# Window attention with depthwise convolutions: V laid out block by block, the convolution written contiguously to PSUM

**Profiler page.** The page is one execution under the profiler, slowest core; times in us unless marked ns, Lnnn a source line. Parts: engine busy times, 40 slices in busy tenths (PEclk is TensorE's granted clock), DMA queues, the critical chain, the costliest instruction groups (busy, mean ns, idle before and its releaser), DMA issues.

```text
span 635.0 us, 26356 instructions; the slowest of 8 cores (623.0 to 635.0 us)
## 1 busy us (share of the span) xinstructions
PE 544.1 (86%) x12117; PEld 414.4 (65%) x12117; DVE 351.8 (55%) x542; ACT 278.3 (44%) x419; POOL 303.3 (48%) x203
## 2 busy tenths in 40 slices
PE   0789999899799999998899999899899999995453
PEld 0556767678667767788566777688577777783221
DVE  8786777642376666623556667413657766332321
ACT  2765666531375644512564455312565553115000
POOL 8344344424557666316476664315577563147000
PEclk9989999898999999999999999798999999897767
DMA  7932232212389999520799999420698976213569
GB/s 182 295 39 39 36 37 38 43 27 36 43 128 161 156 151 129 94 45 2 116 131 163 151 150 147 64 36 2 110 178 122 118 111 78 53 35 67 117 117 167
DMA packets 229885, 62.15 MB, mean 98 GB/s; under 512 B 225424, under 2 KB 229136, under 8 KB 229520
## 3 DMA queue, kind: packets, MB, share of 16 engines
q1 hardware_dynamic: 229776, 60.47, 61.7%
HBM read 14.05 MB, written 12.85 MB: 42 GB/s over the span
## 4 chain that ended last, share of the span: by engine, by line
PE 76%; DVE 7%; DMA 5%; SPq 5%; issue 3%; ACT 3%; POOL 0%; ACTq 0%; DVEq 0%; POOLq 0%
PE ps L492 20%; PE ps L548 15%; PE ps L578 14%; PE ps L505 12%; PE ps L597 10%; DMA O<-vc 4%; PE ps L521 3%; SPq L312 3%; ACT vc L717 2%; DVE bna L808 2%; DVE O L871 1%; SPq L317 1%; DMA PT<-ph 1%; PE ps L463 1%; ACT xf L678 1%
## 5 line engine op out<-in xcount | busy, mean ns | idle before, releaser
L492 PE MATMUL ps<-xn,wqk 128*128 128x392 f16 x768 | 147.0, 340 | 9.6 <-DVE taps L898 3.8
L492 PEld LDWEIGHTS ps<-xn,wqk 128*128 128x128 f16 x768 | 70.2, 98 | 66.4 <-issue 15.2
L597 PE MATMUL ps<-O,wp 128*128 128x392 f16 x384 | 81.9, 368 | 34.7 <-DMA O<-vc 33.9
L505 PEld LDWEIGHTS ps<-wv,xn 128*64 128x64 f16 x3072 | 88.0, 110 | 22.6 <-issue 19.5
L548 PE MATMUL ps<-vc,PT 64*64 64x64 f16 x3072 | 98.2, 235 | 4.1 <-issue 2.9
L505 PE MATMUL ps<-wv,xn 128*64 128x128 f16 x3072 | 98.1, 220 | 2.5 <-issue 2.5
L578 PE MATMUL ps<-vc,taps 128*128 128x64 f16 x1536 | 90.9, 251 | 9.1 <-DVE O L871 5.6
L393 POOL TENSOR_TENSOR Pn<-Pn,rs 128x784 f32<-128x784 f32 x32 | 48.0, 1501 | 105.0 <-DVE rs L862 105.0
L548 PEld LDWEIGHTS ps<-vc,PT 64*64 64x64 f16 x3072 | 92.4, 125 | 8.5 <-issue 4.8
L578 PEld LDWEIGHTS ps<-vc,taps 128*128 128x128 f16 x1536 | 89.0, 127 | 11.4 <-DVE O L871 6.2
L597 PEld LDWEIGHTS ps<-O,wp 128*128 128x128 f16 x384 | 37.6, 104 | 72.1 <-DMA O<-vc 30.3
(11 more groups left out here) (66 smaller groups left out, 538.1 us busy)
## 6 DMA issues: line engine op xcount, KB each, us to landing
out_x<-xb SPq DMA_DIRECT2D x64, 196.0 KB, 4.2
xb<-in_x SPq DMA_DIRECT2D x34, 196.0 KB, 5.1
xb<-in_x SPq DMA_DIRECT2D x2, 1568.0 KB, 16.0
xb<-in_x SPq DMA_DIRECT2D x2, 784.0 KB, 11.6
xb<-in_x SPq DMA_DIRECT2D x2, 588.0 KB, 8.2
PT<-ph SPq DMA_TRANSPOSE x64, 4.0
O<-vc SPq DMA_TRANSPOSE x64, 4.6
O<-in_w_qk_t SPq DMA_DIRECT2D x1, 512.0 KB, 6.1
```

Source lines behind the costliest of these rows:

```text
L492: m = nc.tensor.matmul(tokens(ps[:, QKB + g % 2, 0:ROW]), wqk[:, u, kc, h * P:(h + 1) * P], xn[:, v, r % 2, kc, :, 0:T], start=(n == 0 and ...
L505: m = nc.tensor.matmul(ps[DH * e:DH * (e + 1), VB + b, j % WB * CP:(j % WB + 1) * CP], xn[:, u, r % 2, kc, j], wv[:, v, kc, e], start=(n = ...
L597: m = nc.tensor.matmul(tokens(ps[:, bank + ob, 0:ROW]), wp[:, u, e, ob * P:(ob + 1) * P], xc_t(r)[:, v, :, DH * e:DH * e + T], start=(n == ...
```

**Old kernel.**

| | before |
|---|---|
| time, median of 3 | 636.33 us (634.86 to 638.38) |
| the profiled execution's own time | 637.01 us |
| its span, slowest core | 635.0 us (cores 623.0 to 635.0) |
| TensorE matmul / weight load busy | 544.1 us (86%) / 414.4 us (65%) |
| VectorE / ScalarE / GpSimd busy | 351.8 / 278.3 / 303.3 us |
| chain that ended last | TensorE 76%, VectorE 7%, DMA 5% |
| granted TensorE clock, mean | 0.951 |

**Task.**

```
x  = (x - bn_mean) * g + bn_beta                      # x: (32, 256, 56, 56)
xw = 7x7 blocks of x                                  # 64 blocks of 49 positions per image
q, k = w_qk @ xw (4 heads of 64);  v = w_v @ xw
attn  = softmax(q k^T / 8);   x_spa = attn v
c3, c5, c7 = depthwise 3x3, 5x5, 7x7 of v, within each 7x7 block
xc  = x_spa * attn_w + c3 * c3_w + c5 * c5_w + c7 * c7_w + v
out = x + w_proj @ xc
```

**Change tried.**

`YW` goes from 4 to 1: `vq` holds, for each of 64 blocks, its 128 channels side by side. The attention product's moving operand is then 64 neighbouring elements (before: every 4th). The convolution's moving operand is 64 elements, each 128 elements from the last (before: 16 runs of 4 neighbours, 512 elements from run to run). The convolution's 64 results per channel are written side by side in PSUM (before: at every 8th word), and its two readers, VectorE and ScalarE, read them at a stride of 64 words, in the order of blocks and then channels, as before. The writers of V in SBUF write contiguously as before.

```diff
-    YW = 4
+    YW = 1
...
         def v_parts(u, r, b):
-            x0 = (r * N2 + b * WB) // YW
-            return (vq[:, u, x0], ps[:, VB + b].rearrange("p (y c) -> p c y", y=YW))
+            x0, n = (r * N2 + b * WB) // YW, WB // YW
+            return (vq[:, u, x0:x0 + n], ps[:, VB + b].rearrange("p (x y c) -> p x c y", x=n, y=YW))
 
         def conv_bank(n):
 
-            return (ps[:, CONVB[n]].rearrange("p (w c) -> p w c", c=CB), O_all[:, :, n * CB:(n + 1) * CB])
+            return (ps[:, CONVB[n]].rearrange("p (c w) -> p w c", c=CB), O_all[:, :, n * CB:(n + 1) * CB])
...
-                            to = ps[:, bank].rearrange("p (x y c) -> p x y c", y=YW, c=CB)[:, :, :, c]
+                            to = ps[:, bank, c * NW:(c + 1) * NW].rearrange("p (x y) -> p x y", y=YW)
                             m = nc.tensor.matmul(to, taps[:, at:at + P], vq[:, v, :, cp],
                                                  start=(m8 == 0), stop=(m8 == NP - 1))
...
-                nc.scalar.mul(tmp[:, m % 2], ps[:, CONVB[n]], 1.0 / (UP * UP_OUT)).then_inc(conv_act, 1)
+                nc.scalar.mul(tmp[:, m % 2].rearrange("p (w c) -> p w c", c=CB), conv_bank(n)[0],
+                              1.0 / (UP * UP_OUT)).then_inc(conv_act, 1)
```

**After the run.** New time over old: 1.0978, so slower.

The changed kernel takes 698.49 us (median of 4, 696.16 to 699.90) against 635.60 us (median of 4, 634.58 to 638.38): ratio 1.0978, 95% interval 1.0929 to 1.1027, so 63 us slower. The median core of die 0 goes from 630.5 to 692.7 us, that of die 1 from 628.2 to 691.6.

What follows compares the result with a forecast made beforehand. The prediction took TensorE, busy for 86% of the span, as the bound. From 636.3 us, -18 for the attention product and +51 for the convolution's lone reads gave 669; it predicted 668 us, range 616 to 728.

Steps and rivals of the forecast that it cites:

- Lone elements in the convolution: Convolution's moving operand loses its runs of four: 1.4 ns per lone element, 90 ns a matmul against 57, +51 us.
- The prediction's own dearer case: Convolution's lone reads at the attention product's 1.94 ns a piece: 124 ns a matmul, kernel about 720 us.
- The attention product, contiguous: Attention product reads V side by side instead of every 8th byte: 12 ns saved a pair, 1536 pairs, -18 us.
- The contiguous PSUM output: Convolution's output becomes contiguous; the 128-column weight load, taken to set the 57 ns pace, hides any gain: 0.
- VectorE and ScalarE read PSUM at a stride: The two readers of the convolution's PSUM output now read at a stride: 0, as they have slack.

**Why the kernel became slower, and what the prediction had right and wrong.**

**The main cause.** The new layout of V makes the convolution's moving operand 64 lone elements, 256 bytes apart. TensorE then needs 112 ns for a matmul of 64 columns where the kernel before needed 57. With only this read made contiguous in the changed kernel the time fell from 698.5 to 593.0 us, and the convolution's TensorE time from 172.8 to 54.9 us. The read costs 1.75 to 1.94 ns for each stretch of 16 bytes that it touches: 64 lone elements 112 to 118 ns, 32 pairs of neighbours 59 ns, elements 8 bytes apart 62 ns; 16 stretches (16 runs of four neighbours, or elements 4 bytes apart) reach the 31 to 32 ns of a contiguous read. It does not depend on the clock: 112 ns in a stretch at a granted 1.00 throughout (96 matmuls in 10.77 us, with the results at every 8th word of PSUM as before), 112 at 0.50 (192 in 21.50 us, in the changed kernel). No pair and no four here lay across a multiple of 16 bytes in V, so it is not shown whether the stretches begin at fixed addresses. The Trainium skill, SBUF — State Buffer, section "Door 1: The DMA port swizzle", says that SBUF has lines of 16 bytes and that a step to a new line pays a penalty. By that rule the runs agree on the 16 bytes. It also says that two hits in a line are enough for full bandwidth; here two took 62 ns against 32 with four, so for this moving operand the measurement decides.

**The sum, from medians of a die's cores.** The old order in PSUM is every 8th word. The kernel before: 628 to 630 us. With the attention product alone reading contiguously: 598 to 600, -30. With V block by block but the old order in PSUM, which adds the lone reads: 682 to 686, +85. With the contiguous PSUM output too, the whole change: 692, +8. Together +63, as measured. The +8 is the least sure term: the two kernels were not run side by side.

**Predicted slower, 668 us, most likely; measured 698.5.** The direction and the mechanism of the loss, a read of lone elements slower than what paced the matmul before, held, and the range of 616 to 728, a wide one, contained the time. The size did not: the forecast was +33 us and +63 came. That it is no further off is in part luck, as two misses partly cancel: the loss from the lone reads was +85 us where 51 were forecast, the gain from the attention product 30 us where 18 were. Term by term:

- *Lone elements in the convolution, 1.4 ns each, 90 ns a matmul, +51 us.* Right in kind, too small: 112 ns, 1.75 ns each, +82 us of TensorE time. The 1.4 ns came from ScalarE's strided write, another engine and another direction. The prediction's own dearer case, 1.94 ns for each separate piece of the read, from the attention product's pace (62 ns for 32 pieces), was nearly right; TensorE's own row was the better witness.
- *The attention product, contiguous, -18 us (12 ns for each pair of matmuls that run together).* Right in kind, too small: 62 to 34 ns a pair, -37 us of TensorE time in the changed kernel. In the kernel before, this read alone made contiguous took 41 us off TensorE and about 30 off the span.
- *The contiguous PSUM output, 0, since the weight load sets the convolution's 57 ns.* This step failed. The contiguous order in PSUM alone, with V left in fours, took the kernel to 617.0 us (ratio 0.9731, interval 0.9590 to 0.9873) and the convolution from 57 to 31 ns a matmul, though each still loads 128 columns of weights. What set 57 ns was TensorE's write at every 8th word. The page showed load and matmul busy for nearly equal times (89.0 and 90.9 us), but the two follow each other in a full pipeline, so whichever is slow stretches both: after the change the loads' busy time "rose" to 169.6 us with no load changed. The Trainium skill, TensorE: Matmul & The Clock Gate, section "LDWEIGHTS (loading the stationary operand)", gives columns / 1.2 in ns, 107 for 128, and the section "Weight-path perf modes — Fast Weight Load (FWL) and DoubleRow" about half that, an estimate of 53 ns; the measured 31 ns for load and matmul together overrule it for this kernel. PSUM — Partial Sum Buffer in the Trainium skill, section "Specifications (TRN2)", says that a non-contiguous access pattern slows matmuls significantly; by that rule the trace agrees, 57 against 31 ns. In the changed kernel this gain cannot appear: with either order in PSUM the lone reads hold the convolution at 172.8 and 172.7 us. So the 0 was right for TensorE's time in the convolution, but not for its reason, and about +8 us came with the clock, below.
- *VectorE and ScalarE read PSUM at a stride, 0.* Held: 687 and 599 ns with this order alone, against 688 and 598 ns contiguously for the same tiles.
- *Not in the sum: the clock.* In the changed kernel's second image TensorE's granted clock falls to 0.50 some 5 us into the convolution, with TensorE recorded as busy without a gap, and stays there for most of it, so that what follows starts at half speed: 12 projection matmuls took 3.93 us there against 2.06 with the old order in PSUM. Projection of q and k, attention product and V together are busy for 9.4 us more than with the old order (152.3, 60.8, 103.0 against 148.5, 56.0, 102.2). That the clock stays up with the old order (0.94 in the mean, against 0.82) is measured. Neither half of the change lowers it so far alone: lone reads with the old order left 0.94, the contiguous order with V in fours 0.93 to 0.94. Why both together do is open: both orders keep the same 112 ns and the same count of matmuls.

**What to carry to other kernels.**

Count the 16-byte stretches that a moving operand touches, and price them at about 1.8 ns each, as measured for float16 matmuls of 64 columns; below some 16 stretches the 31 ns of load and matmul are the limit. A layout shared by two matmul stages should give both four or more 2-byte elements a stretch, and a matmul's output should lie contiguously in PSUM; here that output change alone, without the new layout of V, is worth 2.7% (1.3 to 4.1). To learn what sets a matmul's pace, change the addresses alone: equal busy times of load and matmul say nothing about which is the slow one.

**What was not expected of the hardware.**

- A 128x128 float16 weight load and a matmul of 64 columns together take 31 ns at the full clock in a stream (96 in 2.95 us).
- The cost of scattered moving reads is the same at either clock: 112 ns for 64 lone elements at a granted 1.00 and at 0.50.
- VectorE and ScalarE read 512 float32 words of PSUM at a stride of 256 bytes in 687 and 599 ns, as fast as contiguous ones (688 and 598 ns); TensorE, in writing at every 8th word, took 57 instead of 31 ns for 64.
- TensorE is recorded as busy without a gap (4.98 of 4.98 us), and its granted clock falls from 1.00 to 0.50 all the same.
